# Loading a ring of adjacency tiles in 1 MB quads instead of 0.5 MB pairs, in a two-layer graph network on eight cores

## The chip, the cores and the metric

The kernel runs on the 8 cores of one Trainium2 chip (two dies, cores 0 to 3 and 4 to 7). Each core computes 512 of the 4096 output rows and talks to no other core. The metric is the device time of one execution in microseconds (us), that of the slowest core.

## The reference: what is computed

N = 4096 nodes with 128 features; `adj` is a 4096 x 4096 float32 matrix. Two layers, each with a residual:

```python
h = jnp.maximum(_layernorm(x, axis=-1), 0.0)
inv_deg = 1.0 / (jnp.sum(adj, axis=1) + beta)
x = x + inv_deg[:, None] * (adj @ h + beta[:, None] * h) @ kernel + bias      # layer 0
h = jnp.maximum(_layernorm(x, axis=-1), 0.0)
messages = h @ W_msg + b_msg
probs = jax.nn.sigmoid((messages @ W_q) @ (messages @ W_k).T / scale + gate_bias)
aggregated = (probs * adj * adj) @ messages
u = jax.nn.relu(jnp.concatenate([h, aggregated], axis=1) @ W_upd + b_upd)
x = x + layernorm(u) * ln_gamma + ln_beta                                      # layer 1
```

The second layer needs the first layer's result of all 4096 nodes. Each core therefore computes layer 0 for all nodes (the whole of `adj @ h`, 64 MB of adjacency read by every core) and layer 1 for its own 512.

## The kernel before, in words

**Tiling.** The work is 8 blocks b of W = 512 target nodes. Block b sums over 32 chunks of 128 source nodes; two chunks are a unit (b, k), k = 0 to 15, a [128, 2, 512] float32 piece of the transposed adjacency, 0.5 MB. Two units that follow one another are a quad (1 MB), 8 in a block. Units (b, 14) and (b, 15) of blocks 3 to 7 are "native": TensorE multiplies them as float32 (L439, two passes each). The other 14 are split: ScalarE writes the rounded part `tile_hi` (L667), GpSimd (L1060) or, for k = 3, 7, 11, VectorE (L882) writes the rest `tile_lo`, and TensorE makes three products (L422, L423, L426). `tile_hi`/`tile_lo` have 5 slots. VectorE also adds every unit into the column sums `deg_ps` (L865, L868).

**The ring.** Units are loaded by SyncE's queue into `adj`, a ring of RING = 10 unit places. `place_of(b, k)` numbers the units through all blocks; unit k is loaded into the place of the unit that came ten before it, so (b, 8) and (b, 9) take the places of the native units (b-1, 14) and (b-1, 15). `place_free` (from L366) makes SyncE wait until the old unit is used: by TensorE where it was native (L373), by its `tile_lo` where it was split, and by the addition into `deg_ps` in both (L376). `load_quad` (L378, its transfer L382) waits for two places and issues one transfer of 1 MB; `load_unit` (L385, its transfer L388) waits for one and issues 0.5 MB. `landed_count` gives each unit the semaphore, and the count, by which its readers know that it is there (`adj_ready`). Blocks 0 to 2 and the two quads behind block 7 go by `load_quad`, blocks 3 to 7 by `load_unit`.

**The order of the work.** Every engine runs its own fixed program, unit by unit, and each waits in order. Between the units stand the steps of the block before, for block e = b-1: copy of the sums (ScalarE L686, place k = 3), projection (TensorE L471, L473), residual and statistics (VectorE L887 to L847), normaliser (GpSimd L1033 to L1043), the normalised nodes (ScalarE L693, right behind `tile_hi` of k = 11), their transposition (TensorE L480, behind unit 9), message copies (ScalarE L709, L710, right behind `tile_hi` of the next block's unit 0). GpSimd adds a bias (L1053) behind the unit k = 3. In blocks 2 to 7 a second stream runs the gates of layer 1: from block 3 on ScalarE loads `gate_adj` in its own queue (L644, behind the units 3 and 5) and squares it (L732); TensorE makes logits and gated sums (L530).

Of the kernel before, what the change touches and what calls it, by code (L numbers as in the profile page):

```python
# [24 lines left out]
BLOCKS = N // W  # L25
# [3 lines left out]
PAIR = 2  # L29
UNITS = CHUNKS // PAIR  # L30
RING = 10
# [21 lines left out]

GATED_FROM = 2
IN_STREAM = 6

WHOLE_QUADS_UNTIL = 3

F32 = mybir.dt.float32
F32R = mybir.dt.float32r  # L60
# [28 lines left out]
def native(b, k):  # L89
    return k in NATIVE.get(b, ())  # L90
# [26 lines left out]
def gnn_kernel(nc, x, adj_t, weights, rows, cols, out):  # L117
    ctx = ExitStack()
    with ctx:
        def sb(name, shape, dt=F32):  # L120
            return ctx.enter_context(nc.sbuf_tensor(name, shape, dt))
# [4 lines left out]
        def sem(name):  # L126
            return ctx.enter_context(nc.semaphore(name))


        adj = sb("adj", [P, RING, PAIR, W])  # L130
# [61 lines left out]
        adj_landed = [sem(f"adj_landed{r}") for r in range(RING)]  # L192
# [76 lines left out]
        def place_of(b, k):  # L269

            return b * UNITS + k - PAIR

        def whole(b):
            return b < WHOLE_QUADS_UNTIL or b == BLOCKS

        landed_count = {}
        arrivals = {}
        for b in range(BLOCKS + 1):
            for k in range(0 if b else PAIR, UNITS if b < BLOCKS else PAIR * (BLOCKS - IN_STREAM)):
                first = k - k % PAIR if whole(b) else k  # L280
                ring_place = place_of(b, first) % RING
                if k == first:
                    arrivals[ring_place] = arrivals.get(ring_place, 0) + 1
                landed_count[b, k] = ring_place, 16 * arrivals[ring_place]
# [6 lines left out]
        def gate_pair(x, pr):  # L291

            if x < IN_STREAM:
                return gate_adj[:, pr * PAIR:(pr + 1) * PAIR, :]
            return adj_unit(BLOCKS, PAIR * (x - IN_STREAM) + pr)
# [6 lines left out]
        def half_cols(ap, half):  # L302
            return ap[:, half * W // 2:(half + 1) * W // 2]
# [31 lines left out]
        def wait_lo(eng, unit):  # L335
            if unit in LO_POOL:
                eng.wait_ge(lo_pool_ready, LO_POOL.index(unit) + 1)
            else:
                eng.wait_ge(lo_vector_ready, LO_VECTOR.index(unit) + 1)
# [13 lines left out]
        def group_cols(ap, g):  # L353
            return ap[:, GROUP_START[g]:GROUP_START[g] + GROUP_SIZE[g], :]
# [9 lines left out]
        @block.sync  # L364
        def _(sp):
            def place_free(b, k):  # L366

                before = place_of(b, k) - RING
                if before < 0:
                    return  # L370
                b, k = (before + PAIR) // UNITS, (before + PAIR) % UNITS
                if native(b, k):
                    sp.wait_ge(native_used, NATIVES.index((b, k)) + 1)  # L373
                else:
                    wait_lo(sp, (b, k))
                sp.wait_ge(deg_added, b * DEG_OPS + max(k, 1))  # L376

            def load_quad(b, q, source):  # L378
                first = place_of(b, PAIR * q) % RING
                place_free(b, PAIR * q)  # L380
                place_free(b, PAIR * q + 1)
                sp.dma_start(adj[:, first:first + 2, :, :].rearrange("p r a w -> p (r a) w"), source).then_inc(  # L382
                    adj_landed[first], 16)

            def load_unit(b, k, source):  # L385
                here = place_of(b, k) % RING
                place_free(b, k)
                sp.dma_start(adj[:, here, :, :], source).then_inc(adj_landed[here], 16)  # L388

            def load_x(g):  # L390
                sp.dma_start(group_cols(x1, g), group_cols(x, g)).then_inc(x_landed[g], 16)  # L391

            load_x(0)
            for pr in range(2):
                sp.dma_start(gate_pair(0, pr), adj_t[0, 0][:, pr * PAIR:(pr + 1) * PAIR, :]).then_inc(
                    gate_adj_landed[pr], 16)
            for d in range(BLOCKS * QUADS):
                b, q = d // QUADS, d % QUADS
                if whole(b):
                    if d:  # L400
                        load_quad(b, q, adj_t[b, q])
                else:
                    for pr in range(2):
                        load_unit(b, 2 * q + pr, adj_t[b, q][:, pr * PAIR:(pr + 1) * PAIR, :])
                for g in X_AFTER_QUAD.get(d, ()):
                    load_x(g)
                if d == WEIGHTS_AFTER_QUAD:
                    sp.dma_start(w_sb[:, :, :], weights).then_inc(w_landed, 16)
            for x_tail in range(IN_STREAM, BLOCKS):
                load_quad(BLOCKS, x_tail - IN_STREAM, adj_t[0, x_tail])  # L410
            for half in range(2):
                sp.wait_ge(out_ready, half + 1)
                sp.dma_start(half_cols(out, half), half_nodes(node_a, 0, half).rearrange("p a f -> p (a f)")).then_inc(
                    out_stored, 16)
            sp.wait_ge(out_stored, 32)
# [708 lines left out]
```

## Time and profile before

| | us |
|---|---|
| median of 2 timed runs | 311.35 (309.98 to 312.71) |
| the profiled execution, its own time | 311.85 |
| its span on the slowest core, core 0 | 309.6 |
| spans of the eight cores | 304.3 (core 5) to 309.6 |
| busy on core 0: TensorE, VectorE, GpSimd, ScalarE | 293.0, 256.9, 233.1, 186.9 |

The span goes from the first to the last instruction of a core; some 2.2 us of the execution's own time lie around it. Busy time is the sum over an engine's instructions. A transfer's time to landing counts from its issue, so it holds the time in which the transfers before it are moved.

### The profile page before, as it was taken

Reading aid. Unit: us, or ns where it says so; the run is one execution under the profiler, and the core shown is the slowest. Engines: PE = TensorE matmul, PEld = TensorE weight load, DVE = VectorE, ACT = ScalarE, POOL = GpSimd, SP = SyncE. Lnnn points to the kernel's source line nnn. Section 1 sums busy time; section 2 is a strip of 40 time slices with the busy share of each in tenths; the row PEclk is TensorE's granted clock in tenths of the full one; section 3 lists DMA queues with packets and bytes.
Section 4 is the critical chain, followed back from the end, with each engine's and each line's share of the span. In section 5 each row is a group of like instructions: output and inputs, shape, how many; then the busy total and the mean of one; then the engine's idle time right before and its main releaser. Section 6 shows DMA issues by size and latency. Waiting matters only on the chain.

```text
span 309.6 us, 3863 instructions; the slowest of 8 cores (304.3 to 309.6 us)
## 1 busy us (share of the span) xinstructions
PE 293.0 (95%) x1183; PEld 201.9 (65%) x1183; DVE 256.9 (83%) x374; ACT 186.9 (60%) x279; POOL 233.1 (75%) x163
## 2 busy tenths in 40 slices
PE   7789999699999999999999999899999999999991
PEld 7334456467777658876887668665876678866541
DVE  1478978999899995999899998999799958994734
ACT  4285623744577635966498646756596746944641
POOL 3366853894987598979999999869999999950302
PEclk9979999969999999999999999999999999999998
DMA  5999999959789889999999989999899999950000
GB/s 107 388 248 382 332 340 348 332 191 305 213 274 271 267 201 269 179 355 283 242 316 273 305 267 231 313 281 335 227 222 356 278 257 272 296 219 0 0 0 34
DMA packets 18597, 77.46 MB, mean 250 GB/s; under 512 B 2193, under 2 KB 2449, under 8 KB 15378
## 3 DMA queue, kind: packets, MB, share of 16 engines
q1 hardware_dynamic: 16992, 71.97, 76.8%
q10 hardware_dynamic: 1586, 5.26, 6.5%
q8 instruction: 9, 0.15, 0.2%
q14 instruction: 10, 0.08, 0.1%
HBM read 76.96 MB, written 0.26 MB: 249 GB/s over the span
## 4 chain that ended last, share of the span: by engine, by line
PE 63%; DMA 16%; POOL 10%; DVE 5%; SPq 3%; issue 2%; ACT 1%; POOLq 0%; DVEq 0%
PE agg_ps L426 10%; PE agg_ps L422 10%; DMA adj<-in_adj_t 10%; PE agg_ps L423 9%; PE agg_ps L439 9%; PE gate_agg_ps L530 8%; POOL tile_lo L1060 7%; DMA x<-in_x 6%; DVE deg_ps L868 2%; PE logit_ps L422 2%; PE logit_ps L426 2%; PE logit_ps L423 2%; PE scr L485 2%; PE scr L473 2%; SPq L391 2%
## 5 line engine op out<-in xcount | busy, mean ns | idle before, releaser
L1060 POOL TENSOR_TENSOR tile_lo<-adj,tile_hi 128x1024 fp32r<-128x1024 f32 x69 | 174.2, 2551 | 26.2 <-ACT tile_hi L667 25.9
L868 DVE TENSOR_TENSOR deg_ps<-deg_ps,adj 128x1024 f32<-128x1024 f32 x112 | 137.4, 1227 | 8.7 <-DMA adj<-in_adj_t 1.6
L667 ACT ACTIVATE tile_hi<-adj 128x1024 fp32r<-128x1024 f32 x89 | 92.5, 1054 | 43.6 <-DMA adj<-in_adj_t 24.0
L422 PE MATMUL agg_ps<-tile_hi,h_hi 128*128 128x512 f32 x178 | 75.3, 423 | 0.0
L426 PE MATMUL agg_ps<-tile_lo,h_hi 128*128 128x512 f32 x178 | 70.8, 398 | 3.6 <-POOL tile_lo L1060 3.5
L439 PE MATMUL agg_ps<-adj,msg 128*128 128x512 f32 x148 | 70.4, 619 | 3.3 <-ACT msg L653 3.2
L423 PE MATMUL agg_ps<-tile_hi,h_lo 128*128 128x512 f32 x178 | 69.7, 392 | 0.0
L439 PEld LDWEIGHTS agg_ps<-adj,msg 128*128 128x128 f32 x148 | 28.5, 198 | 35.1 <-issue 33.9
L426 PEld LDWEIGHTS agg_ps<-tile_lo,h_hi 128*128 128x128 f32 x178 | 33.6, 189 | 13.2 <-POOL tile_lo L1060 6.1
L882 DVE TENSOR_TENSOR tile_lo<-adj,tile_hi 128x1024 fp32r<-128x1024 f32 x20 | 38.4, 1922 | 2.6 <-ACT tile_hi L667 2.6
L423 PEld LDWEIGHTS agg_ps<-tile_hi,h_lo 128*128 128x128 f32 x178 | 33.7, 189 | 8.7 <-issue 2.4
L422 PEld LDWEIGHTS agg_ps<-tile_hi,h_hi 128*128 128x128 f32 x178 | 33.8, 190 | 8.1 <-issue 2.4
L1033 POOL TENSOR_SCALAR ve_sb<-mean_var_sb 128x4 f32<-128x4 f32 (+1 forms) x11 | 3.6, 325 | 29.2 <-DVE mean_var_sb L847 28.8
L653 ACT ACTIVATE msg<-x,agg_sb 128x128 f32<-128x128 f32 x32 | 13.2, 483 | 15.7 <-POOL agg_sb L1043 15.7
L530 PE MATMUL gate_agg_ps<-gate_adj,msg 128*128 128x512 f32 x48 | 22.6, 592 | 0.0
L739 ACT ACTIVATE logit_ps<-logit_ps,rows_sb 128x1024 f32<-128x1024 f32 x14 | 15.0, 1075 | 7.6 <-PE logit_ps L426 7.6
L843 DVE BATCH_NORM_STATS2 agg_sb<-x 128x6 f32<-128x128 f32 x32 | 6.9, 279 | 12.0 <-DMA x<-in_x 12.0
L530 PEld LDWEIGHTS gate_agg_ps<-gate_adj,msg 128*128 128x128 f32 x48 | 9.1, 190 | 11.5 <-issue 11.2
L865 DVE TENSOR_TENSOR deg_ps<-adj 128x1024 f32<-128x1024 f32 x7 | 13.6, 1944 | 1.4 <-DMA adj<-in_adj_t 0.6
L934 DVE TENSOR_TENSOR gate_adj<-gate_adj,logit_ps 128x1024 f32<-128x1024 f32 x12 | 14.5, 1212 | 0.0
L1053 POOL TENSOR_TENSOR x<-x,rows_sb 128x512 f32<-128x512 f32 x8 | 14.2, 1776 | 0.0
L686 ACT ACTIVATE agg_sb<-agg_ps 128x512 f32<-128x512 f32 x7 | 4.2, 597 | 16.4 <-PE agg_ps L439 16.4
(123 smaller groups left out, 344.8 us busy)
## 6 DMA issues: line engine op xcount, KB each, us to landing
adj<-in_adj_t SPq DMA_DIRECT2D x80, 512.0 KB, 12.6
adj<-in_adj_t SPq DMA_DIRECT2D x25, 1024.0 KB, 10.6
gate_adj<-in_adj_t ACTq DMA_DIRECT2D x10, 512.0 KB, 9.9
x<-in_x SPq DMA_DIRECT2D x8, 256.0 KB, 11.7
gate_adj<-in_adj_t SPq DMA_DIRECT2D x2, 512.0 KB, 7.8
w_sb<-in_weights SPq DMA_DIRECT2D x1, 384.0 KB, 13.8
out<-node_a SPq DMA_DIRECT2D x2, 128.0 KB, 1.7
cols_sb<-in_cols ACTq DMA_DIRECT2D x1, 16.5 KB, 3.2
```

The costliest lines, as they stand in the source:

```text
L422: pe.matmul(dst, w_hi, m_hi, start=start, stop=False)
L423: pe.matmul(dst, w_lo, m_hi, start=False, stop=False)
L426: return pe.matmul(dst, w_hi, m_lo, start=False, stop=stop)
L439: mm = pe.matmul(dst, msg[:, c, :], adj_unit(b, k)[:, i, :], start=start, stop=stop)
L530: mm = pe.matmul(gate_agg_ps[:, :], msg[:, c, :], gate_pair(x, pr)[:, i, :], start=c == 0, stop=c == CHUNKS - 1)
L667: act.activation(tile_hi[:, tile_slot(unit), :, :], adj_unit(b, k), ACT.Copy).then_inc(hi_ready, 1)
L739: act.activation(logits_of(m)[:, :, :], logits_of(m)[:, :, :], ACT.Sigmoid, bias=GATE_BIAS, scale=float(F) ** -0.5).then_inc(sig_ready, 1)
L868: dve.tensor_tensor(deg_ps[:, :, :], deg_ps[:, :, :], here, ALU.add).then_inc(deg_added, 1)
L882: dve.tensor_tensor(tile_lo[:, s, :, :], adj_unit(b, k), tile_hi[:, s, :, :].bitcast(F32), ALU.subtract).then_inc(lo_vector_ready, 1)
L934: dve.tensor_tensor(gate_pair(x, pr), gate_pair(x, pr), logits_of(m)[:, :, :], ALU.mult).then_inc(gate_ready, 1)
L1053: pool.tensor_tensor(here, here, BIAS0.unsqueeze(1).broadcast_to([P, GROUP_SIZE[g], F]), ALU.add).then_inc(bias_added, 1)
L1060: pool.tensor_tensor(tile_lo[:, s, :, :], adj_unit(b, k), tile_hi[:, s, :, :].bitcast(F32), ALU.subtract).then_inc(lo_pool_ready, 1)
```

## The change

`load_unit` and the choice between the two forms go; all adjacency transfers are quads. With it `landed_count` gives both units of a quad one semaphore in all blocks. Nothing else is edited; the ring, the tile sizes and the programs of the compute engines keep their order.

```diff
-WHOLE_QUADS_UNTIL = 3
...
-        def whole(b):
-            return b < WHOLE_QUADS_UNTIL or b == BLOCKS
...
-                first = k - k % PAIR if whole(b) else k
+                first = k - k % PAIR
...
-            def load_unit(b, k, source):
-                here = place_of(b, k) % RING
-                place_free(b, k)
-                sp.dma_start(adj[:, here, :, :], source).then_inc(adj_landed[here], 16)
...
-                if whole(b):
-                    if d:
-                        load_quad(b, q, adj_t[b, q])
-                else:
-                    for pr in range(2):
-                        load_unit(b, 2 * q + pr, adj_t[b, q][:, pr * PAIR:(pr + 1) * PAIR, :])
+                if d:
+                    load_quad(b, q, adj_t[b, q])
```

SyncE's queue before, from the load of unit (4, 5) to that of (4, 13); `waits` names what the engine waits for ahead of the instruction:

```order
L388 DMA adj<-in_adj_t 128x1024 [waits deg_added,lo_vector_ready]
L388 DMA adj<-in_adj_t 128x1024 [waits deg_added,lo_pool_ready] x2
L388 DMA adj<-in_adj_t 128x1024 [waits deg_added,native_used] x2
L388 DMA adj<-in_adj_t 128x1024 [waits deg_added,lo_pool_ready] x3
L388 DMA adj<-in_adj_t 128x1024 [waits deg_added,lo_vector_ready]
```

and in the changed kernel, from the quad of (4, 6) and (4, 7) to that of (4, 12) and (4, 13):

```order
L377 DMA adj<-in_adj_t 128x2048 [waits lo_pool_ready,deg_added]
L377 DMA adj<-in_adj_t 128x2048 [waits native_used,deg_added]
L377 DMA adj<-in_adj_t 128x2048 [waits lo_pool_ready,deg_added]
L377 DMA adj<-in_adj_t 128x2048 [waits lo_vector_ready,deg_added,lo_pool_ready]
```

Two rows of 1024 columns, each with the waits of its own place, have become one of 2048 with the waits of both; the row with `native_used` now needs both native units.

ScalarE's program before, from `tile_hi` of unit (5, 10) to that of (6, 1). `adj_landed8` is the semaphore of ring place 8; `node_a` are the normalised nodes, `node_b` and `msgt_hi` the message copies:

```order
L667 ACTIVATE tile_hi<-adj 128x1024 [waits split_used,adj_landed8]
L667 ACTIVATE tile_hi<-adj 128x1024 [waits split_used,adj_landed9]
L693 ACTIVATE node_a<-x,ve_sb 128x128 [waits h2_turned,shift_ready]
L693 ACTIVATE node_a<-x,ve_sb 128x128 x3
L667 ACTIVATE tile_hi<-adj 128x1024 [waits split_used,adj_landed0]
L732 ACTIVATE gate_adj<-gate_adj 128x1024 [waits gate_adj_landed1]
L667 ACTIVATE tile_hi<-adj 128x1024 [waits split_used,adj_landed1]
L701 ACTIVATE node_b<-agg_ps 128x512 [waits msg_turned,h2_turned]
L739 ACTIVATE logit_ps<-logit_ps,rows_sb 128x1024 [waits logit_ready]
L667 ACTIVATE tile_hi<-adj 128x1024 [waits split_used,adj_landed4]
L709 ACTIVATE node_b<-scr,cols_sb 128x512 [waits msgt_split,msgt_ready]
L710 ACTIVATE msgt_hi<-scr,cols_sb 128x512
```

and in the changed kernel:

```order
L653 ACTIVATE tile_hi<-adj 128x1024 [waits split_used,adj_landed8] x2
L679 ACTIVATE node_a<-x,ve_sb 128x128 [waits h2_turned,shift_ready]
L679 ACTIVATE node_a<-x,ve_sb 128x128 x3
L653 ACTIVATE tile_hi<-adj 128x1024 [waits split_used,adj_landed0]
L718 ACTIVATE gate_adj<-gate_adj 128x1024 [waits gate_adj_landed1]
L653 ACTIVATE tile_hi<-adj 128x1024 [waits split_used,adj_landed0]
L687 ACTIVATE node_b<-agg_ps 128x512 [waits msg_turned,h2_turned]
L725 ACTIVATE logit_ps<-logit_ps,rows_sb 128x1024 [waits logit_ready]
L653 ACTIVATE tile_hi<-adj 128x1024 [waits split_used,adj_landed4]
L695 ACTIVATE node_b<-scr,cols_sb 128x512 [waits msgt_split,msgt_ready]
L696 ACTIVATE msgt_hi<-scr,cols_sb 128x512
```

No instruction has moved; the odd unit's wait (`adj_landed9`, `adj_landed1`) has become that of the quad (`adj_landed8`, `adj_landed0`), and the even unit waits for the same.

## Rows read from the trace of the kernel before

**Rows 1.** Windows, core 0: blocks 3 to 7 on TensorE; us and columns in the first line.
```profile
core 0: us, PE busy (x) PEld busy (x) DVE busy (x) ACT busy (x) POOL busy (x), PEclk, DMA share, GB/s
115.40:148.60 33.20, 33.20 (x149) 24.93 (x148) 29.19 (x35) 22.75 (x31) 29.56 (x16) 1.00 0.99 274
148.60:182.00 33.40, 33.40 (x149) 24.83 (x148) 31.48 (x37) 23.34 (x32) 32.84 (x17) 1.00 0.96 287
182.00:216.60 34.60, 33.67 (x149) 24.69 (x148) 32.12 (x38) 23.48 (x32) 30.46 (x16) 1.00 0.97 279
216.60:251.30 34.70, 33.87 (x148) 24.64 (x147) 31.49 (x39) 23.43 (x32) 34.46 (x18) 1.00 0.96 271
251.30:283.90 32.60, 32.60 (x143) 24.21 (x142) 25.22 (x33) 21.69 (x27) 23.39 (x13) 1.00 0.72 218
```

**Rows 2.** Windows, core 5: its blocks 5 and 7, same columns.
```profile
179.70:212.90 33.20, 33.20 (x149) 24.83 (x148) 30.83 (x37) 23.26 (x32) 32.87 (x17) 1.00 0.94 284
...
246.10:278.60 32.50, 32.50 (x143) 24.13 (x141) 27.36 (x35) 21.59 (x26) 23.40 (x13) 1.00 0.70 211
```

**Rows 3.** Waits of core 0 between 90 and 283 us: total, times, longest.
```profile
ACT tile_hi L667 <- DMA adj<-in_adj_t: 14.4, 12, 3.3
POOL tile_lo L1060 <- ACT tile_hi L667: 13.4, 9, 3.8
```

**Rows 4.** Timeline of TensorE, core 0, at its two gaps.
```profile
200.22 0.66 PE L480 MATMUL agg_ps<-ident,node_a 128*128 128x128 f32 x4 [0.93 <-ACT node_a L693]
...
233.86 0.50 PE L426 MATMUL agg_ps<-tile_lo,h_hi 128*128 128x512 f32 x1 [0.68 <-POOL tile_lo L1060]
```

**Rows 5.** Timeline of ScalarE, core 0: units (5,11), (6,0), then block 5's sums.
```profile
197.57 1.06 ACT L667 ACTIVATE tile_hi<-adj 128x1024 fp32r<-128x1024 f32 x1 [1.43 <-DMA adj<-in_adj_t]
198.54 1.63 ACT L693 ACTIVATE node_a<-x,ve_sb 128x128 f32<-128x128 f32 x4
...
207.88 1.06 ACT L667 ACTIVATE tile_hi<-adj 128x1024 fp32r<-128x1024 f32 x1 [3.26 <-DMA adj<-in_adj_t]
...
215.99 0.60 ACT L686 ACTIVATE agg_sb<-agg_ps 128x512 f32<-128x512 f32 x1 [2.58 <-PE agg_ps L439]
216.49 1.05 ACT L667 ACTIVATE tile_hi<-adj 128x1024 fp32r<-128x1024 f32 x1
```

**Rows 6.** Timeline of GpSimd, core 0, units (6,0) to (6,2), bias, (6,4) on.
```profile
209.02 9.02 POOL L1060 TENSOR_TENSOR tile_lo<-adj,tile_hi 128x1024 fp32r<-128x1024 f32 x3 [2.92 <-ACT tile_hi L667]
218.01 1.29 POOL L1053 TENSOR_TENSOR x<-x,rows_sb 128x512 f32<-128x512 f32 x1
219.26 7.08 POOL L1060 TENSOR_TENSOR tile_lo<-adj,tile_hi 128x1024 fp32r<-128x1024 f32 x3
```

**Rows 7.** ScalarE, core 0: units (4,0) and (7,0), with block 3's and block 6's sums.
```profile
138.59 1.06 ACT L667 ACTIVATE tile_hi<-adj 128x1024 fp32r<-128x1024 f32 x1 [1.25 <-DMA adj<-in_adj_t]
...
148.00 0.60 ACT L686 ACTIVATE agg_sb<-agg_ps 128x512 f32<-128x512 f32 x1 [2.13 <-PE agg_ps L439]
...
239.87 1.06 ACT L667 ACTIVATE tile_hi<-adj 128x1024 fp32r<-128x1024 f32 x1 [1.85 <-DMA adj<-in_adj_t]
...
250.73 0.60 ACT L686 ACTIVATE agg_sb<-agg_ps 128x512 f32<-128x512 f32 x1 [3.61 <-PE agg_ps L439]
```

**Rows 8.** Timeline of SyncE, core 0: the issues of units (6,8) and (6,9).
```profile
212.55 0.33 SPq L388 DMA_DIRECT2D adj<-in_adj_t  x1
...
215.99 0.33 SPq L388 DMA_DIRECT2D adj<-in_adj_t  x1
```

**Rows 9.** Windows, core 0, before and after that hold; columns as in rows 1.
```profile
206.00:213.00 7.00, 7.00 (x26) 4.28 (x25) 6.83 (x6) 5.12 (x7) 4.08 (x3) 1.00 0.99 382
217.00:219.00 2.00, 2.00 (x11) 1.63 (x10) 1.86 (x2) 1.21 (x2) 2.00 (x2) 1.00 0.85 59
```

**Rows 10.** DMA issues of core 0: count, KB each, median us to landing.
```profile
adj<-in_adj_t SPq DMA_DIRECT2D x80, 512.0 KB, 12.6
adj<-in_adj_t SPq DMA_DIRECT2D x25, 1024.0 KB, 10.6
```

**Rows 11.** DMA of the whole of core 0 in 40 slices: GB/s.
```profile
GB/s 107 388 248 382 332 340 348 332 191 305 213 274 271 267 201 269 179 355 283 242 316 273 305 267 231 313 281 335 227 222 356 278 257 272 296 219 0 0 0 34
```

## The prediction

> **What bounds the kernel now.** I read the windows first, one for each block of TensorE. In an undisturbed block TensorE is busy for every one of its 33.2 us; core 5 shows that in block 5 and, with 32.5 us, in block 7 [rows 2]. Core 0, the slowest, has blocks of 33.2, 33.4, 34.6, 34.7 and 32.6 us [rows 1]: 0.2, 1.4, 1.5 and 0.1 us more than core 5's shape, 3.2 us in all, in the blocks that load by pairs. So the instruction stream of TensorE is the floor and 3.2 us is everything that a better supply of tiles could give back there. The granted clock is 1.00 in all five windows.
>
> Then the waits: ScalarE's rounding of a unit waits for the adjacency transfer 12 times, 14.4 us in all, and hands most of it on to GpSimd, 13.4 us [rows 3]. The timeline tells where TensorE pays. Its first gap, 0.93 us at 200.22, ends with the normalised nodes from ScalarE, its second, 0.68 us at 233.86, with a `tile_lo` from GpSimd [rows 4]. Both go back to a landing:
>
> - Path A. Unit (5,11) lands at 197.57; only behind its rounding does ScalarE come to the normalised nodes, 198.54 plus 1.63 is 200.17 [rows 5], and TensorE's transposition stands at 200.22. Landing of k = 11, to TensorE behind unit 9, without slack in that block.
> - Path B. Unit (6,0) lands at 207.88 [rows 5]. GpSimd starts on it at 209.02 and from there on has no gap: three units, the bias, the next units at 219.26 [rows 6]. It could have begun (6,4) when ScalarE had rounded it, 216.49 plus 1.05 is 217.54 [rows 5], so it is 1.7 us late, and the block is 1.5 us too long. GpSimd gains nothing inside the block, so lateness at (b,0) stays until TensorE has used it up. Landing to the copy of the last sums is 215.99 less 207.88, 8.1 us, in block 6; it would have to be 1.5 us more, about 9.6, to cost nothing. Blocks 4 and 7 had 9.4 and 10.9 [rows 7], and they lost 0.2 and 0.1.
>
> So two landings in a block matter, k = 11 and the next block's k = 0, and on core 0 they sit on the edge.
>
> **What the change does, part by part.**
>
> *The even unit waits for the odd one.* Before, ScalarE rounds k = 10 while k = 11 is still on its way; now both come together and k = 11 is rounded behind k = 10. A rounding is 1.06 us and the next starts 0.97 us behind it [rows 5], so path A becomes 1.0 us longer. On path B, k = 0 comes when k = 1 has come: 0.5 MB later. At 382 GB/s [rows 9] that is 1.4 us, at the 271 to 287 GB/s of a whole block [rows 1] 1.8 to 1.9; I take 1.4, since that window is the one in which (6,0) and its neighbours landed. By blocks: 4 goes from 9.4 to 8.0, 1.6 short where it lost 0.2, so +1.4; 5 is set by path A, +1.0; 6 +1.4; 7 goes from 10.9 to 9.5, +0.1; block 3 I put at nothing. Sum 3.9. A block that ends later gives the loads behind it more time, so a stall in block 4 eases path B of block 5 and so on, though path A, whose loads wait for TensorE's native units, moves with TensorE and isn't eased. I take off 0.3: 3.6 us.
>
> Of this the Trainium skill says, in "DMA: Bandwidth & Descriptors", section "Why a DMA increments its semaphore by 16 and not by 1", that only the full count of 16 means that the data have landed, and that a value between tells nothing of which bytes have. By that rule the first half of a quad is of no use before the second, which is this term as it stands; no row here shows a reader that starts on a half.
>
> *The transfer is issued when both places are free.* Where the queue is full this costs nothing, since the engines move what was issued earlier: they are 0.96 to 0.99 busy over blocks 3 to 6 [rows 1]. Once in a block it isn't full, at the native units: (6,8) is issued at 212.55, (6,9) only at 215.99, 3.44 us later [rows 8], and at 217 to 219 us the core moves 59 GB/s [rows 9], so that the queue had nearly run dry, with (6,8) already gone out. Now (6,8) is held until 215.99 too. Its 0.5 MB are moved behind the gap and not ahead of it, 1.4 us at 382 GB/s, and everything behind it, (6,10), (6,11) and so on to (7,0), can be that much later. This comes in each of the blocks 3 to 7. Lower end: nothing, where later units catch up in a queue that isn't the limit. Upper end: 1.4 us in each of five blocks, 7.0. Block 3 has slack at both landings and block 7 at one, and blocks 4 to 6 partly recover, for their own stall gives time; I take 1.8, a quarter, nearer to the lower end, because the row of the median landing (12.6 us for a pair against 3.44 of hold [rows 10, 8]) says that most units wait in a queue that is not empty.
>
> *Larger transfers.* A quad of 1 MB lands in 10.6 us in the median, a pair of 0.5 MB in 12.6 [rows 10]. That compares other blocks with other demand. Where the core takes all that it can get, by quads in slices 4 to 8, it moves 332 to 382 GB/s; by pairs the best slice has 356 [rows 11]. I see no difference in rate and take 0; the ends are a gain of all of the 3.2 us of stalls, and a loss of nothing.
>
> *Fewer instructions.* 80 issues become 40, 0.33 us each [rows 8], on a queue that stands waiting in between: 0. VectorE's additions of an even unit come later too, but VectorE is on neither path: 0, and if that cover were gone it would show as places handed back later, which is within the 7.0 above. The gates' transfers in ScalarE's queue share the engines with the larger ones; the waits that end with a landing are those for the adjacency [rows 3, 5, 7], so 0 too, and a delay of them would again be within the 7.0.
>
> *Sum.* 3.6 + 1.8 + 0 + 0 = 5.4 us on the profiled execution's 311.85, 317.2. That execution is 0.5 us above the median of the runs; from the median it is 311.35 + 5.4 = 316.8, 1.8% more. A measurement of this kernel can tell about 2% from no change, and 2% is 6.2 us, so the forecast is a loss that stays just inside.
>
> **The rivals.**
>
> *Ring too short, slower by more than 2%.* For: five quads are fewer steps than ten pairs, the hold of 3.44 us comes in every block, and both critical landings lie behind it. If every block from 4 to 7 pays 1.4 for the partner and 1.4 for the hold, that is 11.2; block 7's and block 4's slack takes some 2 off: 9.2, and 320.6. Against: the engines are 0.96 busy or more for most of a block, so the queue is rarely dry. It decides from the point at which (b,10) and (b,11) land over 13 us behind TensorE's start of the block, in all blocks and not in one: on core 0 that start is 182.0 in block 5 and the landing 197.57, 15.6 [rows 1, 5].
>
> *Hidden, no change.* For: core 5 runs the same program and has no stall in block 5 [rows 1, 2], so what core 0 loses is how its transfers happen to fall, and if several cores slow a little, all transfers gain. Then only the partner's term of blocks 5 and 6 is left, about half of it: +1.2, 312.6. Against: blocks 4 and 7 sit close to the edge as well [rows 7].
>
> *The larger transfer is the better one, faster.* For: the 10.6 against 12.6 us [rows 10]. If the waits of [rows 3] went away, the 3.2 us of stalls would too, less 1.0 for the partner's wait: -2.2, 309.2. It can't be much more: TensorE's floor stands. The Trainium skill says, in "DMA: Bandwidth & Descriptors", section "Measured (HBM→SBUF, 128 partitions, SWDGE, issued from GpSimd)", to batch transfers to at least 1 MiB for three quarters of the peak or more. The change does that. Here the trace does not bear it out yet: pairs reach 356 GB/s.
>
> **How the numbers follow.** Forecast (+3.6 to +8) 0.45, ring too short 0.2, hidden 0.22, faster 0.13. The low end of the range leaves out about half of the faster case, 310.3; the high end takes in the centre of the ring case, 321.5. Slower by over 2%, above 317.6: the ring case's 0.2 and two fifths of the forecast's, 0.38. Faster by over 2%, below 305.1, would need twice the stalls that there are: 0.02. Within 2%: 0.6.
>
> **What would show it.** In the changed profile TensorE's undisturbed block is 33.2 us still on some core. Core 0's or another core's blocks 4 to 6 are 1 to 3 us above that, and the gaps end with `node_a` from ScalarE (path A) or `tile_lo` from GpSimd (path B). ScalarE rounds (b,10) and (b,11) and also (b,0) at the end of a wait for the transfer, with the partner about 1 us behind. Around the native quad the GB/s fall lower or for longer than the 59 of now. The prediction is wrong if ScalarE's waits for the adjacency fall below 14.4 us, if blocks 3 to 7 stay at 33.2 on all cores, or if TensorE waits on anything else.

## The result and the profile after

| | median, us | runs | ratio to before, 95% interval |
|---|---|---|---|
| before, beside it | 311.50 (309.43 to 312.71) | 10 | |
| changed kernel | 314.66 (313.73 to 315.45) | 11 | 1.0111 (1.0085 to 1.0137) |

The change costs 1.1%, about 3.5 us (2.6 to 4.3), less than the 5.4 us forecast. The profiled execution took 315.34 us; its spans go from 304.3 us (core 7) to 313.1 us (core 4). Core 4 is the core to read. Windows, one for each of its blocks 3 to 7, columns as in [rows 1]:

```profile
116.30:149.50 33.20, 33.20 (x148) 24.92 (x147) 29.08 (x37) 22.48 (x31) 31.36 (x16) 1.00 0.84 278
149.50:183.60 34.10, 33.44 (x148) 24.75 (x147) 30.43 (x36) 23.46 (x33) 31.95 (x16) 1.00 0.85 277
183.60:220.80 37.20, 35.26 (x148) 25.98 (x147) 32.74 (x38) 23.43 (x33) 32.73 (x17) 0.95 0.77 255
220.80:254.80 34.00, 33.38 (x148) 24.73 (x148) 30.37 (x36) 23.25 (x33) 32.17 (x16) 1.00 0.79 278
254.80:287.40 32.60, 32.60 (x143) 24.23 (x143) 26.72 (x35) 21.54 (x27) 22.73 (x13) 1.00 0.64 226
```

and core 7, its blocks 3 and 5:

```profile
113.20:146.40 33.20, 33.20 (x148) 24.92 (x148) 29.08 (x36) 22.32 (x31) 31.44 (x16) 1.00 0.85 278
179.60:212.80 33.20, 33.20 (x148) 24.84 (x148) 30.80 (x37) 23.39 (x33) 32.82 (x17) 1.00 0.85 285
```

The undisturbed block is 33.2 us still. Core 4 has 0.9, 4.0 and 0.8 us more in blocks 4, 5 and 6; before, core 0 had 3.2 us over the same blocks [rows 1]. The DMA share, the last number but one, is 0.77 to 0.85 in blocks 3 to 6, where it was 0.96 to 0.99. Where TensorE pays, core 4 (timeline of TensorE):

```profile
167.30 0.66 PE L466 MATMUL agg_ps<-ident,node_a 128*128 128x128 f32 x4 [0.66 <-ACT node_a L679]
...
200.99 0.50 PE L412 MATMUL agg_ps<-tile_lo,h_hi 128*128 128x512 f32 x1 [1.22 <-POOL tile_lo L1046]
...
202.91 1.11 PE L466 MATMUL agg_ps<-ident,node_a 128*128 128x128 f32 x4 [0.72 <-ACT node_a L679]
...
238.57 0.66 PE L466 MATMUL agg_ps<-ident,node_a 128*128 128x128 f32 x4 [0.62 <-ACT node_a L679]
```

Three of these four gaps are path A, one in each of the blocks 4 to 6; before, the two paths had one each [rows 4]. The fourth, 1.22 us at 200.99, is `tile_lo` of unit (5,9), and it too begins with a landing, that of the native quad. ScalarE's timeline on core 4:

```profile
194.29 1.06 ACT L653 ACTIVATE tile_hi<-adj 128x1024 fp32r<-128x1024 f32 x1 [3.33 <-DMA adj<-in_adj_t]
...
197.42 1.05 ACT L653 ACTIVATE tile_hi<-adj 128x1024 fp32r<-128x1024 f32 x1
...
199.32 1.99 ACT L653 ACTIVATE tile_hi<-adj 128x1024 fp32r<-128x1024 f32 x2
201.21 1.64 ACT L679 ACTIVATE node_a<-x,ve_sb 128x128 f32<-128x128 f32 x4
...
207.84 1.06 ACT L653 ACTIVATE tile_hi<-adj 128x1024 fp32r<-128x1024 f32 x1 [0.19 <-DMA adj<-in_adj_t]
...
220.26 0.60 ACT L672 ACTIVATE agg_sb<-agg_ps 128x512 f32<-128x512 f32 x1 [3.61 <-PE agg_ps L425]
```

The rounding at 194.29 is unit (5,8), at the end of a wait of 3.33 us; (5,9) follows at 197.42, (5,10) and (5,11) at 199.32, the normalised nodes at 201.21. What makes path A late in this block is no longer the landing of k = 11 but that of k = 8, which stands ahead in the same program of ScalarE. Over the eight cores 14 of the 40 blocks (3 to 7 of each) are longer by 0.3 us or more. In 8 of them, with 12.1 of the 16.7 us, (b,10) had landed before ScalarE came to it, and the late one was (b,8); in the other 6, with 4.6 us, ScalarE took up (b,10) as it landed. The landing of (b,8) sorts the blocks: in the 22 where it lands up to 7.6 us behind the block's start none is 0.1 us too long, and of the 18 where it lands later 14 are. Path B: (6,0) is rounded at 207.84, 12.4 us ahead of the copy of the last sums at 220.26, where block 6 had 8.1 before [rows 5]; it has slack.

The stalls are not spread evenly: cores 0, 2, 4 and 6 have 4.0, 2.8, 5.8 and 3.6 us of them over blocks 3 to 7, cores 1, 3, 5 and 7 at most 0.4. In each of the 12 executions of the changed kernel on record the spans of cores 0 and 1 differ by 3.4 to 6.8 us, and so do those of 2 and 3, 4 and 5, 6 and 7, by 2.0 to 8.2; either of the two can be the longer. What two such cores share was not tested.

Why (5,8) lands so late is in the queue. SyncE's timeline has the native quad's issue, and the windows around it the data moved:

```profile
183.12 0.33 SPq L377 DMA_DIRECT2D adj<-in_adj_t  x1
```

```profile
176.00:180.00 4.00, 4.00 (x17) 2.52 (x16) 3.83 (x4) 2.60 (x3) 4.00 (x3) 1.00 0.89 350
180.00:185.00 5.00, 5.00 (x21) 3.11 (x21) 4.90 (x5) 1.54 (x2) 4.33 (x3) 1.00 0.13 35
185.00:190.00 5.00, 5.00 (x32) 4.42 (x31) 3.02 (x8) 2.22 (x3) 5.00 (x3) 1.00 1.00 235
```

35 GB/s over 5 us, where before it was 59 GB/s over 2 [rows 9]. Over equal widths and all 40 blocks, the lowest rate of any 5 us near the start of a block is 167 GB/s on the mean before (114 to 238) and 44 in the changed kernel (0 to 124). The native quad is issued at 183.12, behind the release of its second place, and lands at 194.29, 11.2 us later. The 40 slices tell the same of every block:

```profile
GB/s 165 315 261 380 330 352 329 272 219 297 242 278 323 227 166 299 288 373 176 224 278 350 352 113 328 320 342 113 147 376 366 319 84 329 368 160 0 0 0 34
```

Slices of 113, 113, 147 and 84 stand where before the lowest from the fifteenth slice on was 179 [rows 11]. Last, the waits of core 4 between 90 and 283 us, columns as in [rows 3], and its DMA issues:

```profile
POOL tile_lo L1046 <- ACT tile_hi L653: 15.1, 15, 4.0
...
ACT tile_hi L653 <- DMA adj<-in_adj_t: 10.6, 9, 3.3
```

```profile
adj<-in_adj_t SPq DMA_DIRECT2D x65, 1024.0 KB, 10.4
gate_adj<-in_adj_t ACTq DMA_DIRECT2D x10, 512.0 KB, 10.3
```

ScalarE waits less for the adjacency than before, 10.6 us against 14.4 [rows 3], in a kernel that takes longer. The total of that wait is not what is paid; the place of each wait is.

### The profile page after: what moved, and what is told of

It is laid out like the page before. It is cut to its first block, busy times and chain, and to the rows that moved or that the text cites. A ratio compares the mean times of both kernels' runs of the same rounds, so it can differ in the third digit from the quotient of the medians.

```text
span 313.1 us, 3823 instructions; the slowest of 8 cores (304.3 to 313.1 us)
## 1 busy us (share of the span) xinstructions
PE 291.2 (93%) x1183; PEld 200.6 (64%) x1183; DVE 256.2 (82%) x374; ACT 186.5 (60%) x279; POOL 236.0 (75%) x163
## 4 chain that ended last, share of the span: by engine, by line
PE 50%; DMA 19%; DVE 13%; ACT 6%; issue 5%; SPq 4%; POOL 1%; POOLq 0%; DVEq 0%; ACTq 0%
DMA adj<-in_adj_t 12%; DVE deg_ps L854 9%; PE gate_agg_ps L516 9%; PE agg_ps L425 7%; PE agg_ps L412 7%; DMA x<-in_x 7%; PE agg_ps L408 7%; PE agg_ps L409 7%; ACT tile_hi L653 3%; PE logit_ps L408 2%; SPq L377 2%; PE scr L471 2%; SPq L381 2%; PE logit_ps L409 2%; PE logit_ps L412 2%
## 5 line engine op out<-in xcount | busy, mean ns | idle before, releaser
L425 PE MATMUL agg_ps<-adj,msg 128*128 128x512 f32 x148 | 69.2, 607 | 5.4 <-ACT msg L639 4.6
L412 PE MATMUL agg_ps<-tile_lo,h_hi 128*128 128x512 f32 x178 | 70.0, 393 | 4.0 <-POOL tile_lo L1046 4.0
L425 PEld LDWEIGHTS agg_ps<-adj,msg 128*128 128x128 f32 x148 | 27.7, 194 | 37.2 <-issue 34.3
L412 PEld LDWEIGHTS agg_ps<-tile_lo,h_hi 128*128 128x128 f32 x178 | 33.4, 188 | 12.8 <-POOL tile_lo L1046 5.7
L868 DVE TENSOR_TENSOR tile_lo<-adj,tile_hi 128x1024 fp32r<-128x1024 f32 x20 | 37.4, 1868 | 1.5 <-ACT tile_hi L653 1.5
L1019 POOL TENSOR_SCALAR ve_sb<-mean_var_sb 128x4 f32<-128x4 f32 (+1 forms) x11 | 2.7, 249 | 29.5 <-DVE mean_var_sb L833 29.1
L639 ACT ACTIVATE msg<-x,agg_sb 128x128 f32<-128x128 f32 x32 | 13.2, 482 | 16.9 <-POOL agg_sb L1029 16.9
L516 PEld LDWEIGHTS gate_agg_ps<-gate_adj,msg 128*128 128x128 f32 x48 | 9.1, 190 | 11.5 <-issue 11.5
L1039 POOL TENSOR_TENSOR x<-x,rows_sb 128x512 f32<-128x512 f32 x8 | 16.0, 2012 | 0.0
## 6 DMA issues: line engine op xcount, KB each, us to landing
gate_adj<-in_adj_t ACTq DMA_DIRECT2D x10, 512.0 KB, 10.3
x<-in_x SPq DMA_DIRECT2D x8, 256.0 KB, 13.2
```

What stands on the lines that cost most here:

```text
L412: return pe.matmul(dst, w_hi, m_lo, start=False, stop=stop)
L425: mm = pe.matmul(dst, msg[:, c, :], adj_unit(b, k)[:, i, :], start=start, stop=stop)
L516: mm = pe.matmul(gate_agg_ps[:, :], msg[:, c, :], gate_pair(x, pr)[:, i, :], start=c == 0, stop=c == CHUNKS - 1)
L868: dve.tensor_tensor(tile_lo[:, s, :, :], adj_unit(b, k), tile_hi[:, s, :, :].bitcast(F32), ALU.subtract).then_inc(lo_vector_ready, 1)
L1039: pool.tensor_tensor(here, here, BIAS0.unsqueeze(1).broadcast_to([P, GROUP_SIZE[g], F]), ALU.add).then_inc(bias_added, 1)
```

## The experiments

Each kernel is given against the kernel before, and "stalls" are the time by which blocks 3 to 7 are longer than their undisturbed shape (33.2 us, 32.5 for block 7), summed over the five, mean over the eight cores. The landings of the table are worked out from the traces: the time at which both units can be read, from the block's first product on TensorE, mean over five blocks of eight cores; the lead is from (b,0) being readable to the last product of the block before.

| kernel | ratio, 95% interval | stalls, us | (b,8), (b,9) | (b,11) | lead of (b,0) |
|---|---|---|---|---|---|
| before | 1 | 1.2 | 1.1, 6.4 | 12.2 | 11.5 |
| changed | 1.0111 (1.0085 to 1.0137) | 2.1 | 7.5 | 12.1 | 11.5 |
| e1 native by pairs | 1.0002 (0.9974 to 1.0030) | 1.1 | 0.4, 6.1 | 11.1 | 11.7 |
| e2 native quad only | 1.0049 (1.0022 to 1.0075) | 2.0 | 7.4 | 12.8 | 11.4 |
| e3 hold only | 1.0108 (1.0074 to 1.0141) | 3.4 | 6.4, 8.5 | 13.6 | 10.7 |
| e4 partner only | 1.0081 (1.0057 to 1.0106) | 2.5 | 6.2 | 12.2 | 10.5 |
| e5 both, in halves | 1.0220 (1.0165 to 1.0275) | 5.8 | 8.4 | 13.5 | 9.8 |
| e6 partner, (b,8) only | 1.0011 (0.9981 to 1.0040) | 1.9 | 6.8 | 12.4 | 11.6 |
| e7 hold, (b,8) only | 1.0187 (1.0146 to 1.0229) | 3.5 | 6.5, 8.6 | 13.7 | 10.8 |
| e8 next quad first | 1.0098 (1.0059 to 1.0137) | 2.3 | 8.4 | 1.1 | 13.5 |
| e9 quad between natives | 0.9935 (0.9910 to 0.9959) | 0.06 | 0.9, 8.4 | 4.7 | 12.8 |
| e10 gates by chunks | 1.0072 (1.0046 to 1.0099) | 3.4 | 1.3, 6.0 | 11.7 | 11.0 |
| e11 changed, gates by chunks | 1.0239 (1.0199 to 1.0279) | 5.2 | 7.4 | 11.3 | 11.3 |
| e12 e9's order by pairs | 1.0055 (1.0028 to 1.0083) | 1.8 | 1.9, 10.3 | 6.2 | 12.0 |

The stalls are of one profiled execution each, the ratios of 5 to 12 runs; where they differ, the ratio decides.

### The parts of the change

**e1**, the changed kernel, but the native quad's units are loaded one by one from block 3 on:

```diff
+        def whole(b, q):
+            return b < WHOLE_QUADS_UNTIL or b == BLOCKS or q != 4
...
+                if whole(b, q):
+                    if d:
+                        load_quad(b, q, adj_t[b, q])
+                else:
+                    for pr in range(2):
+                        load_unit(b, 2 * q + pr, adj_t[b, q][:, pr * PAIR:(pr + 1) * PAIR, :])
```

> The changed kernel with one quad of each of the blocks 3 to 7 taken back: (b,8) and (b,9), which follow the two native units, are loaded by pairs. Theory H (the hold: the 0.5 MB that could go out 3.4 us earlier): the time is that of the kernel before, ratio 0.998 to 1.004, and TensorE's gap behind unit 9 falls under 1 us on every core. Theory P (every even unit waits for its partner): seven of eight quads are left, so ratio 1.008 to 1.011. Theory S (the larger transfers themselves, their packets of 8 KB beside others of 4 KB): as P, 1.008 to 1.011.

Measured: 1.0002 (0.9974 to 1.0030), as the hold (H) would have it. The whole loss goes with this one quad of eight.

**e2**, before, with only that quad whole (`or q == 4` in `whole`).

> The kernel before with one quad only in each of the blocks 3 to 7, (b,8) with (b,9). H: the whole loss is there, ratio 1.008 to 1.013, and ScalarE waits for the transfer at (b,8). P: (b,8) waits for (b,9), but that pair had 2 to 6 us of slack before, so ratio 0.998 to 1.004. S: an eighth of the loss, 1.000 to 1.003.

Measured: 1.0049 (1.0022 to 1.0075), under half of the loss: under H's range, with an interval that reaches into those of the other two. The native quad does harm by itself, and the other seven are not free while it stands.

**e3**, before, with SyncE waiting for both places ahead of either transfer; two transfers of 0.5 MB with a semaphore each remain:

```diff
             def load_unit(b, k, source):
                 here = place_of(b, k) % RING
-                place_free(b, k)
...
                 else:
+                    place_free(b, 2 * q)
+                    place_free(b, 2 * q + 1)
                     for pr in range(2):
```

> The kernel before, but in blocks 3 to 7 SyncE waits for both places of a quad and then issues two transfers of 0.5 MB, each with its own semaphore: the late issue without the shared landing and without the larger transfer. H: 1.008 to 1.013. P: 0.998 to 1.004. S: 0.998 to 1.004.

**e4**, before, with the readers of the even unit waiting for the odd one's landing as well:

```diff
                 eng.wait_ge(adj_landed[ring_place], count)
+                if WHOLE_QUADS_UNTIL <= b < BLOCKS and k % PAIR == 0:
+                    ring_place, count = landed_count[b, k + 1]
+                    eng.wait_ge(adj_landed[ring_place], count)
```

> The kernel before, but in blocks 3 to 7 every reader of an even unit also waits for the landing of its odd partner; transfers and their issues as before: the shared landing without the late issue. H: 0.999 to 1.004. P: 1.008 to 1.012, with ScalarE's waits for the transfer up from 14.4 us on core 0. My prediction put 3.6 of 5.4 us on this term, which would be 1.011. S: 1.000.

**e5**, before, with the edits of e3 and e4 together: the changed kernel in all but the size of the transfer.

> Late issue and shared landing in blocks 3 to 7 as in the changed kernel, but each quad as two transfers of 0.5 MB. Of the four runs before, each half of the change cost as much alone (1.0108 and 1.0081) as both with the large transfer (1.0111), and quads everywhere but at the native units cost nothing (1.0002). Theory G (the large transfer gives back what the waits take): 1.016 to 1.020 here. Theory N (the waits aren't additive, size does nothing): 1.009 to 1.013, as the changed kernel.

Measured: e3 1.0108, e4 1.0081, e5 1.0220. In microseconds of 311.7 the hold costs 3.4 (2.3 to 4.4), the partner's wait 2.5 (1.8 to 3.3), both together 6.9 (5.1 to 8.6). So e3 came out as H expected and e4 as P: both mechanisms cost time, and e5 is nearest to theory G, above its range of 1.016 to 1.020 but with an interval that holds it. The changed kernel differs from e5 in one thing, one transfer of 1 MB with one issue and one semaphore in place of two of 0.5 MB, and costs 3.5. So the larger transfer gives back 3.4 us (1.5 to 5.3, the two errors added as squares). What TensorE waits for, for the slowest core of e3 and then of e5 (waits, 113 to 283 us):

```profile
PE agg_ps L427 <- POOL tile_lo L1061: 2.1, 3, 0.7
PE agg_ps L481 <- ACT node_a L694: 1.2, 1, 1.2
```

```profile
PE agg_ps L484 <- ACT node_a L697: 3.4, 4, 1.2
PE agg_ps L430 <- POOL tile_lo L1064: 2.7, 3, 1.0
```

Both paths are late there. Counting blocks that are longer by 0.3 us or more: in e3 13.6 of some 27 us lie in blocks whose gaps of TensorE end with a `tile_lo` alone (path B), 2.9 in blocks where they end with `node_a` (path A), and 7.6 in two blocks that have both, with `node_a` ending the larger gap; in e4 it is 10.3, 4.2 and 1.4 of 18.5. In e3 21 us, and in e4 some 14, lie in blocks with a lead of (b,0) under 9.7 us. In the changed kernel no lead is under 9.7, and path B costs nothing.

**e6** and **e7** take e4's and e3's edit for units 8 and 9 alone.

> The kernel before, but only the readers of (b,8) in blocks 3 to 7 wait for (b,9) too, which is issued 3.4 us behind it. If the 0.0081 of the shared landing alone came from this pair, whose partner is the latest of all: 1.006 to 1.009. If it came from the other seven: 1.000 to 1.003.

> The kernel before, but in blocks 3 to 7 SyncE waits for both native units and then issues (b,8) and (b,9) as two transfers; nothing else is held. H: the hold at the native units is what costs, 1.005 to 1.011 (the same with one large transfer gave 1.0049). If the late issue of the other seven quads made the 1.0108: 1.000 to 1.004.

Measured: e6 1.0011, e7 1.0187. The partner's wait costs nothing at (b,8), so e4's price is of the other seven quads. e7 is a miss of the expectation: the hold of this one quad costs as much as that of all eight (e3), or more, and 1.4% more than e2, which has the same hold and one larger transfer. Its landings are like e3's. That the hold is dear at the native quad is shown; why e7 is dearer than e3 is open.

### The order of the loads

**e8**, the changed kernel with quad (b,10/11) ahead of the native one, which SyncE could issue while the native units are still in use:

```diff
                 b, q = d // QUADS, d % QUADS
+                if b >= 3 and q in (4, 5):
+                    q = 9 - q
```

> The changed kernel, but from block 3 on SyncE loads the quad (b,10) with (b,11) ahead of (b,8) with (b,9): its places are free some 3.5 us before the native units are. H (the queue runs dry behind the native wait, 4.8 us in block 5 of core 4): the queue stays filled, ratio 0.995 to 1.003. If running dry isn't the cause (G or N by waits at readers): 1.008 to 1.013, or more, since (b,8) lands behind one more MB.

Measured: 1.0098. H missed, and the other case of the expectation came. The queue no longer runs dry (the lowest rate of any 5 us near the start of a block is 206 GB/s on the mean, 44 in the changed kernel), but (b,8) and (b,9) now lie behind one more MB and land at 8.4 us on the mean, 0.9 later than in the changed kernel. A full queue is not enough; the unit that is wanted first has to be early in it.

**e9** has both: (b,8) alone, then quad (b,10/11), then (b,9) alone.

```diff
+                if whole(b, q):
+                    if d and not (b >= WHOLE_QUADS_UNTIL and q == 5):
+                        load_quad(b, q, adj_t[b, q])
+                else:
+                    load_unit(b, 2 * q, adj_t[b, q][:, 0:PAIR, :])
+                    load_quad(b, q + 1, adj_t[b, q + 1])
+                    load_unit(b, 2 * q + 1, adj_t[b, q][:, PAIR:2 * PAIR, :])
```

> After, but from block 3 on the place of (b,8) is waited for and loaded alone (0.5 MB), then quad (b,10/11), then (b,9) alone. If what the hold costs is the dry queue together with the late (b,8), this takes both away: (b,8) lands within 4 us of the block's start again and the transfer behind it is in the queue 3.5 us earlier, so 0.994 to 1.000 of before. If it is only the late (b,8), it is as in e1 (1.000, 0.997 to 1.003). If (b,9), now behind one more MB, becomes the late one, 1.003 to 1.010.

Measured: 309.62 us, 0.9935 (0.9910 to 0.9959), faster than both kernels by an interval that leaves out no change. Its slowest core, core 2, windows of blocks 3 to 7:

```profile
115.40:148.60 33.20, 33.20 (x149) 24.92 (x148) 29.08 (x37) 22.50 (x31) 31.14 (x16) 1.00 0.90 285
148.60:181.80 33.20, 33.20 (x149) 24.80 (x147) 29.84 (x36) 23.55 (x32) 32.03 (x16) 1.00 0.92 285
181.80:215.00 33.20, 33.20 (x149) 24.83 (x147) 30.77 (x37) 23.40 (x32) 32.82 (x17) 1.00 0.88 286
215.00:248.20 33.20, 33.20 (x149) 24.86 (x148) 30.84 (x37) 23.43 (x32) 32.87 (x17) 1.00 0.90 289
248.20:280.70 32.50, 32.50 (x143) 24.11 (x141) 27.37 (x35) 21.57 (x26) 23.44 (x13) 1.00 0.66 211
```

No core of it has a stall of 0.1 us in these blocks. What still differs between its cores lies ahead of block 3, which starts at 112.8 to 115.3 us, and behind block 7; nothing here touches either.

**e12** asks whether the order alone does it: the same order, all by pairs.

```diff
-                    for pr in range(2):
-                        load_unit(b, 2 * q + pr, adj_t[b, q][:, pr * PAIR:(pr + 1) * PAIR, :])
+                    for k in {4: (8, 10, 11, 9), 5: ()}.get(q, (2 * q, 2 * q + 1)):
+                        pr = k % 2
+                        load_unit(b, k, adj_t[b, k // 2][:, pr * PAIR:(pr + 1) * PAIR, :])
```

> Before, all by pairs from block 3 on, but in the order (b,8), (b,10), (b,11), (b,9). It parts the two things that the quad between the natives has over before (0.9935): the order, by which (b,10) and (b,11) are in the queue 3.5 us earlier and never behind TensorE's release of the second native unit, and the larger transfers. If the order alone does it: 0.991 to 0.996, and blocks 3 to 7 have less than 0.3 us over their shape on every core. If the larger transfers are needed too: 0.997 to 1.002, with stalls of 0.5 us or more left on several cores.

Measured: 1.0055 (1.0028 to 1.0083), slower than before, and above both ranges that were expected. Both kernels have core 0 start block 3 at 114.4 us, so ScalarE's rounding of (3,9) can be set side by side, e12 and then e9:

```profile
127.69 1.06 ACT L668 ACTIVATE tile_hi<-adj 128x1024 fp32r<-128x1024 f32 x1 [2.40 <-DMA adj<-in_adj_t]
```

```profile
125.24 1.04 ACT L668 ACTIVATE tile_hi<-adj 128x1024 fp32r<-128x1024 f32 x1
```

and SyncE's queue (q1) in the stretch from 114 to 118 us, packets, MB, share of the time of 16 engines, e12 and then e9:

```profile
q1 hardware_dynamic: 174, 0.64, 83.6%
```

```profile
q1 hardware_dynamic: 162, 1.06, 87.8%
```

This is the starkest stretch, with 1.7 times the data in about as many packets. As a mean over 40 blocks, the first 4 us of a block move 1.04 MB in 170 packets in e9, with 86% of engine time, and 0.97 MB in 267 packets in e12, with 92%; the difference is the same way and far smaller. (b,9) is there at 8.4 us in e9 and at 10.3 in e12. Order and size are needed together: that is shown by the ratios, 0.9935 against 1.0055. How much of the later landing comes from the smaller packets isn't shown.

### What makes the larger transfer better

A quad goes out in packets of 8 KB, a pair in packets of 4 KB. Two theories: the larger packet is cheaper per byte (E), or it wins a larger share against the gates' queue (R), since the queues take turns.

**e10** is before, and **e11** the changed kernel, with each gate load split into two transfers of one chunk, so in packets of 2 KB:

```diff
-                act.dma_start(gate_pair(x, pr), adj_t[0, x][:, pr * PAIR:(pr + 1) * PAIR, :]).then_inc(
-                    gate_adj_landed[pr], 16)
+                for i in range(PAIR):
+                    act.dma_start(gate_pair(x, pr)[:, i:i + 1, :],
+                                  adj_t[0, x][:, pr * PAIR + i:pr * PAIR + i + 1, :]).then_inc(gate_adj_landed[pr], 16)
```

> Before, but each transfer of the gates' adjacency in ScalarE's queue goes out as two of one chunk each, 2 KB to a packet in place of 4 KB; the adjacency ring is untouched (4 KB packets). Theory R (the two queues take turns packet by packet, so the larger packet gets the larger share; that is what quads of 8 KB packets gave back between e5 and the changed kernel): while both queues are full the adjacency gets two parts in three in place of half, and the time is 0.993 to 0.999 of before. Rival E (the gain of the large transfer is its own efficiency and has nothing to do with the other queue): the share may move, the time doesn't, 0.997 to 1.003, or is longer for the smaller packets.

> The changed kernel, with the gates' transfers as in e10 (2 KB packets against the quads' 8 KB). Theory R: the adjacency gets four parts in five where both queues are full, the late quads (b,8/9) and (b,10/11) land earlier, and the time is 1.000 to 1.007 of before, against 1.011 for the changed kernel. Rival E: 1.009 to 1.013, as the changed kernel.

Measured: 1.0072 (1.0046 to 1.0099) and 1.0239 (1.0199 to 1.0279). R expected a gain and missed in both; E allowed for a loss in e10, and missed e11, which costs twice what it expected. Queues of the whole span (q1 SyncE's, q10 ScalarE's; packets, MB, share of 16 engines), for before, e5, the changed kernel and e11, in this order:

```profile
q1 hardware_dynamic: 16992, 71.97, 76.8%
q10 hardware_dynamic: 1586, 5.26, 6.5%
```

```profile
q1 hardware_dynamic: 16992, 71.97, 72.5%
```

```profile
q1 hardware_dynamic: 11232, 71.96, 68.3%
q10 hardware_dynamic: 1586, 5.26, 6.4%
```

```profile
q10 hardware_dynamic: 3026, 5.26, 7.7%
```

Share by span by 16: q1 takes 3804 us of engine time before (0.768 x 309.6 x 16), 3688 in e5 and 3422 in the changed kernel. These are the slowest cores, and cores differ: over all eight the means are 3687 (3602 to 3804), 3605 (3511 to 3758) and 3481 (3422 to 3555). So the changed kernel spends 3.4% less than e5 for the same bytes, where before and e5, with the same packets, differ by 2.2% themselves. The single packets tell it more clearly, means over all cores: one of 4 KB takes 0.210 us in e5 and one of 8 KB 0.388 in the changed kernel, 7% less than two of 4 KB. The gates' queue takes 321 us on the slowest core of the changed kernel and 390 on that of e11, where 1440 packets of 4 KB have become 2880 of 2 KB; over all cores it is 310 against 343, 11% more (and 307 before against 345 in e10, 12%). So E holds as far as it goes: packets cost time of their own, and the larger transfer saves some 124 us of engine time (3605 less 3481), 8 us of all 16 engines in a span of 313.

R's premise holds roughly. Where both queues have work in the changed kernel and in e11, they move about as many packets, whatever their size; 190 to 194 us of the changed kernel (core 4), then of e11 (core 3), columns as before:

```profile
q1 hardware_dynamic: 134, 0.97, 66.1%
q10 hardware_dynamic: 107, 0.40, 26.4%
```

```profile
q1 hardware_dynamic: 132, 1.00, 68.0%
q10 hardware_dynamic: 115, 0.20, 28.2%
```

Over all stretches of 2 us with more than 20 packets of the gates, SyncE's queue moves 1.0 times as many in the median in both kernels (before: 1.4), but single stretches differ: a tenth of them lie under 0.5, and a tenth over 2.1 (changed kernel) or 1.5 (e11).

But in e11 the gates come too late. Their median time to landing is 13.2 us, against 10.3 in the changed kernel, and ScalarE waits for them (waits, core 3, 90 to 283 us):

```profile
ACT gate_adj L719 <- DMA gate_adj<-in_adj_t: 12.3, 7, 3.6
...
PE scr L471 <- ACT node_b L688: 5.1, 3, 2.1
```

In e10 (b,9) and (b,11) can be read 0.4 to 0.5 us earlier than before, as R has it, and ScalarE waits 2.7 us for the gates on the slowest core, where it waited for none before.

What fails is R's conclusion. The share that the adjacency gains is taken from a stream that has little slack itself, and the smaller packets cost engine time that both streams need; the ten further issues also take ScalarE's own time. How the loss of e10 and e11 divides among the three isn't shown. Of the 3.4 us that the larger transfer gives back, how much is packet cost and how much share against the gates isn't parted by these runs.

## Why the prediction came out as it did

**Direction and class** came out: slower, inside 2%, 314.66 in a range of 310.3 to 321.5. The sum was 5.4 us; the measurement is 3.5 (2.6 to 4.3), an interval that leaves 5.4 out.

**The bound.** TensorE's block of 33.2 us as the floor and stalls of some 3 us on the slowest core as all there is to win: confirmed by e9, which has the floor on all cores and gains 0.65%, 2 us.

**The partner's wait**, 3.6 us: e4 measured 2.5 (1.8 to 3.3). The mechanism was right, and path B has the larger part of e4's stalls, 10.3 to 11.7 of 18.5 us; the size was too large by 1.1 us. The prediction took 1.4 us from the lead of (b,0); e4's lead is 1.0 us shorter (11.5 to 10.5). And in the changed kernel none of this is left on path B, where 2.9 of the 3.9 us before the deduction had been put.

**The hold**, 1.8 us with ends of 0 and 7.0: e3 measured 3.4 (2.3 to 4.4), inside the ends. The value was drawn to the lower end with the argument that most units wait in a queue that isn't empty. The hold comes at the one place where the queue is nearly empty, and what it delays is not only "everything behind it" but (b,8) itself: readable at 1.1 us before, at 7.5 in the changed kernel, with 10.8 as the worst, where path A wants it at about 7.6 (in e9's core 2, which has no stall, ScalarE rounds (5,8) at 189.37, 7.6 us behind the block's start at 181.8). The prediction named only k = 11 as path A's landing and never asked for the slack of k = 8. e1 shows that without this quad the loss is gone.

**Larger transfers**, 0 with ends of a gain of 3.2 and nothing: measured a gain of 3.4 us (1.5 to 5.3). This is the step that failed. The prediction looked for a higher rate where the core takes all that it can get, found 356 against 382 GB/s in slices of different stages, and saw none. The saving is, at least in part, in the engines' time for a byte. The trace before had a hint of it, since it holds both sizes in one queue: 0.216 us for a packet of 4 KB and 0.386 for one of 8 KB, means over all cores, though from different stages. Beside that, the larger transfer may gain against the gates' queue. By the Trainium skill, "DMA: Bandwidth & Descriptors", section "Measured (HBM→SBUF, 128 partitions, SWDGE, issued from GpSimd)", transfers should be batched to at least 1 MiB, for three quarters of the peak or more; the prediction gave that rival 0.13 because pairs reached 356 GB/s. The comparison of e5 with the changed kernel goes the same way, with 3.4% of engine time.

**The sum.** 2.5 + 3.4 is 5.9; together the two measured 6.9 (5.1 to 8.6), so they add up within the error. The changed kernel's 3.5 is 3.4 below that, which is how the third term was measured. The errors of the first two, -1.1 and +1.6, nearly cancelled, and the third term was put at 0: that the total landed within 2 us and inside the range is in part luck.

**Fewer issues, VectorE's additions, the gates**, 0 each: no row contradicts the first two. ScalarE waits for no gate transfer on the changed kernel's slowest core, but e11 shows how near they stand.

**What would show it.** The gaps ended with `node_a` and a `tile_lo`, and the rate around the native quad fell lower and for longer, as said. Blocks 4 to 6 of the slowest core were 0.8 to 4.0 us longer, where 1 to 3 had been said, and that `tile_lo` was the native quad's, not path B's. Three points failed: (b,0) was hardly waited for (0.19 us ahead of (6,0)); in 8 of the 14 stalled blocks (b,10) was not waited for either; and ScalarE's waits for the adjacency fell to 10.6 us, below the 14.4 that was to refute the forecast. That mark was ill chosen: with quads the second unit's wait is inside the first one's, and a wait on a path with slack costs nothing.

**The rivals.** "Ring too short" named the native hold and both landings, and its mechanism was at work, but on path A alone and in 14 of 40 blocks, not in all: 3.5 us in place of 9.2. Its mark, (b,10) and (b,11) over 13 us behind the block's start, was met in 10 of 40 blocks. "Hidden" put 312.6 us and is 2.1 us too low; what it leant on, cores without a stall, is there on cores 1, 3, 5 and 7, but the slowest core sets the time. "The larger transfer is the better one" was right in its term and was outweighed.

## What to carry to other kernels

When loads are merged, look at the merged load that waits for the latest release, and ask for the slack of its first reader, not of the last one in the queue. Merge the others, keep that one apart, and put a load whose place is already free between its halves (e9); the order alone or the size alone did not do it (e12, the changed kernel). And before giving one stream a greater share of the queues, ask how much slack the other one has.

## What had not been expected of the hardware

**A stall costs more than its gap.** Core 4's block 5 is 4.0 us too long with 1.9 us of gaps. The windows behind the gaps, core 4:

```profile
200.00:202.50 2.50, 1.19 (x4) 0.67 (x4) 1.83 (x2) 2.50 (x6) 2.50 (x2) 1.00 0.99 301
203.00:204.60 1.60, 1.60 (x6) 1.48 (x7) 1.60 (x2) 1.60 (x2) 0.99 (x2) 0.50 0.98 348
204.60:206.20 1.60, 1.60 (x5) 1.24 (x4) 1.50 (x2) 1.57 (x3) 1.60 (x1) 0.50 1.02 364
```

TensorE is busy for 1.19 of 2.50 us, and from 203.0 to 206.2 the granted clock is 0.50, the 1.2 GHz level. Its timeline in that stretch:

```profile
204.24 0.63 PE L409 MATMUL logit_ps<-q_hi,msgt_lo 128*128 128x512 f32 x1
204.67 0.63 PE L412 MATMUL logit_ps<-q_lo,msgt_hi 128*128 128x512 f32 x1
```

Matmuls of 512 columns follow each other every 0.43 us, where 0.23 is usual; 3.2 us at half the rate lose about 1.6. The single gaps of 0.6 to 0.7 us in blocks 4 and 6 left the clock at 1.00. So did two larger ones on core 0 of the same execution, 1.37 us ahead of 199.11 and 0.72 ahead of 201.03: the lengths of the gaps alone don't tell whether the clock falls. In e3 it fell at a gap of 2.52 us (core 5, 236.8), and e5, e7 and e11 have such a block as well.

**Small packets cost.** 11% more engine time for the gates' queue in e11, mean over eight cores, with twice the packets. The Trainium skill, "DMA: Bandwidth & Descriptors", section "Why small descriptors are slow (HBM only)", has a fixed overhead for each packet, in cycles; the direction agrees, and the size of the overhead can't be told from rows in which the engines also wait for memory. Its section "Queues, rings and completion order" says that an engine goes round its queues packet by packet; the rows of 190 to 194 us, 134 packets against 107 and 132 against 115 with bytes of 2.4 and 5 to 1, agree, and so does the median of 1.0 above; before, with 1.4, it is further off.
